# A fourth raw buffer for the second context chunk, and the bias row made one stage earlier

### What does this kernel compute?

```python
x = x + softmax((layernorm(x) @ Wq) @ (ctx @ Wk).T * SCALE, masked) @ (ctx @ Wv) @ Wo   # by head
z = layernorm(x)
light = gelu(rmsnorm(z) * gamma_l @ w1_l.T + b1_l) @ w2_l.T + b2_l
scores = coor_descent(z @ routing_token, n_iters=50, k=576)
chosen = top_k(scores, 512)
heavy = gelu(rmsnorm(z[chosen]) * gamma_h @ w1_h.T + b1_h) @ w2_h.T + b2_h
x = x + light + scatter(heavy, chosen)
```

### What was edited?

The second context chunk (index 1) gets a buffer `raw_3`, which lies over the first half of `qlo`; its load waits for the last scores of the pass before in place of the split of the first chunk, and is issued ahead of the store of the reciprocals of the last block. The copies and the subtraction that make `bias_row` move from the start of the light stage into the last chunk of the projection, TensorE waits for them at the first result tile in place of the first hidden tile, and the queue of the first loads of the light stage (`light.sp`: first z chunks, gammas, biases) is placed one chunk earlier.

```diff
--- before.py
+++ after.py
@@ -106,7 +106,7 @@
 
 
 ORDER = ((True, 0), (True, 1), (False, 0), (True, 2), (False, 1), (True, 3))
-RAW_SLOT = (0, 0, 1, 2, 0, 1)
+RAW_SLOT = (0, 3, 1, 2, 0, 1)
 
 
 def tiles_to(c):
@@ -207,7 +207,7 @@
                 load_x(c + 2)
             if c + 4 < LCHUNKS:
                 load_o(c + 4)
-            if c == LCHUNKS - 2:
+            if c == LCHUNKS - 3:
                 light.sp(sp)
             store_z(c)
 
@@ -391,6 +391,8 @@
         ks = sb("b_ks", [P, HALF, M], F32R)
         vs = sb("b_vs", [P, M // P, HALF, P], F32R)
         qhi = sb("b_qhi", [P, HALF, N], F32R)
+        with ExitStack() as over_qlo:
+            raw_3 = sb("b_raw_3", [P, KT, CH], F32, over_qlo)
         qlo = sb("b_qlo", [P, HALF, N], F32R)
         lowest = sb("b_lowest", [P, 2 * NT, 2])
         sums = sb("b_sums", [P, 2 * NT, 2])
@@ -407,7 +409,7 @@
         with ExitStack() as weighing:
             w_in = sb("b_w_in", [P, KT, 3, HC], F32, weighing)
         mask_add = sb("b_mask_add", [P, 2 * NT, M], BF16)
-        raws = (raw_0, raw_1, raw_2)
+        raws = (raw_0, raw_1, raw_2, raw_3)
         with ExitStack() as later:
             light_ps = later.enter_context(nc.psum_tensor("d_ps", [P, 8, CH], F32))
         with ExitStack() as later:
@@ -423,7 +425,7 @@
         const_ready = sem("const_ready")
         passed = sem("passed")
         w_loaded = sem("w_loaded")
-        raw_loaded = [sem(f"raw_loaded{n}") for n in range(3)]
+        raw_loaded = [sem(f"raw_loaded{n}") for n in range(4)]
         x_hi, x_lo = sem("x_hi"), sem("x_lo")
         tile_done = sem("tile_done")
         tile_hi, tile_lo = sem("tile_hi"), sem("tile_lo")
@@ -548,9 +550,13 @@
                 if c in (2, 3):
 
                     wait_alone(sp, passed, pv_done, RING + it * G)
+                elif c == 1:
+
+                    if it:
+                        sp.wait_ge(scored, it * QK)
                 else:
 
-                    before = {0: -1, 1: 1, 4: 2, 5: 3}[c]
+                    before = {0: -1, 4: 1, 5: 3}[c]
                     wait_alone(sp, passed, x_lo, 1 + it * CHUNKS + before)
                     if c == 5 and it % HALVES == 0:
 
@@ -636,11 +642,11 @@
 
                         sp.wait_ge(piece_stored, 32 * W_PIECES)
                         load_weights(1)
+                    if j == BLOCKS - 1 and it < B * HALVES - 1:
+                        load_chunk(next_b, it + 1, 1)
                     sp.wait_ge(inverted, it * BLOCKS + j + 1)
                     sp.dma_start(r_row[j % 2].rearrange("(p t) -> p t", p=P),
                                  recip[:, j % 2, :]).then_inc(r_out[j % 2], 16)
-                    if j == BLOCKS - 1 and it < B * HALVES - 1:
-                        load_chunk(next_b, it + 1, 1)
                     sp.wait_ge(r_out[j % 2], 16 + it * 8 * 16 + j // 2 * 16 + 16)
 
                     sp.wait_ge(o_scaled, it * BLOCKS + j + 1)
@@ -1263,6 +1269,10 @@
         act.wait_ge(projection.projected, (LCHUNKS - 1) * TILE)
         for n in range(KT):
             turned_hi(act, 0, n)
+        act.wait_ge(b2_loaded, 32)
+        act.wait_ge(bias_made, 1)
+        act.activation(bias_row[0:1, :], b2_in[0:1, :], ACT.Copy).then_inc(bias_made, 1)
+        act.activation(bias_row[32:33, :], b2_in[32:33, :], ACT.Copy).then_inc(bias_made, 1)
 
     def turned_lo(dve, c, n):
         if c == LCHUNKS:
@@ -1279,6 +1289,11 @@
                 dve.wait_ge(small_loaded, 32)
                 dve.wait_ge(projection.projected, (LCHUNKS - 1) * TILE)
             turned_lo(dve, 0, n)
+        if t == 3:
+            dve.wait_ge(b2_loaded, 32)
+            dve.wait_ge(bias_made, 3)
+            dve.tensor_tensor(bias_row[32:33, :], b2_in[32:33, :], f32(bias_row[32:33, :]),
+                              ALU.subtract).then_inc(bias_made, 1)
 
     def turn(pe, c, n):
         if c == LCHUNKS:
@@ -1423,10 +1438,6 @@
             act.activation(e[:, :], above[:, :], ACT.Exp).then_inc(exped, 1)
 
         exponent(0)
-        act.wait_ge(b2_loaded, 32)
-        act.wait_ge(bias_made, 1)
-        act.activation(bias_row[0:1, :], b2_in[0:1, :], ACT.Copy).then_inc(bias_made, 1)
-        act.activation(bias_row[32:33, :], b2_in[32:33, :], ACT.Copy).then_inc(bias_made, 1)
         for c in range(LCHUNKS):
             hidden(c, 0)
             turned_hi(act, c + 1, 0)
@@ -1559,10 +1570,6 @@
                 step(2)
 
         step()
-        dve.wait_ge(b2_loaded, 32)
-        dve.wait_ge(bias_made, 3)
-        dve.tensor_tensor(bias_row[32:33, :], b2_in[32:33, :], f32(bias_row[32:33, :]),
-                          ALU.subtract).then_inc(bias_made, 1)
         for c in range(LCHUNKS + 1):
             before_turned(c)
             after_turned(c)
@@ -1585,6 +1592,9 @@
         def result(c, t):
             if c < 0:
                 return
+            if c == 0 and t == 0:
+                pe.wait_ge(pick_made, 3)
+                pe.wait_ge(bias_made, 4)
             pe.wait_ge(g_is_lo, (c + 1) * ML)
             if c:
 
@@ -1597,8 +1607,6 @@
                       for gg, w in ((g_hi, w2_hi), (g_lo, w2_hi), (g_hi, w2_lo))
                       for m in range(ML)]).then_inc(y_done, 1)
 
-        pe.wait_ge(pick_made, 3)
-        pe.wait_ge(bias_made, 4)
         for c in range(LCHUNKS):
             hidden(c, 0)
             hidden(c, 1)
```

### Where does the old version spend its time?

How to read it: one execution, slowest core, us unless ns; L and a number is a source line. 1 busy time by engine, 2 the same in 40 slices (tenths; PEclk the granted TensorE clock), 3 DMA queues, 4 the chain that set the end, 5 groups by cost and what they waited for, 6 DMA issues and landing times.

```text
span 2564.6 us, 43294 instructions
## 1 busy us (share of the span) xinstructions
PE 2466.4 (96%) x15584; PEld 2194.9 (86%) x15584; DVE 2007.3 (78%) x3842; ACT 1752.4 (68%) x3168; POOL 719.0 (28%) x951
## 2 busy tenths in 40 slices
PE   7999999999999999999999999999999798899997
PEld 6899899889988998899899889988998676688886
DVE  7899799889988997898899889988997695652232
ACT  6788688778877886888588778877886662111110
POOL 1254133304431441144133404331341012330110
PEclk9999999999999999999999999999999899899999
DMA  5123232313232214222231313231227666310100
GB/s 220 44 63 97 100 102 40 110 56 108 40 122 68 57 42 138 82 50 42 99 100 40 109 56 108 41 123 35 55 36 238 216 236 207 125 50 1 50 33 17
DMA packets 119323, 227.97 MB, mean 89 GB/s; under 512 B 33442, under 2 KB 43714, under 8 KB 115012
## 3 DMA queue, kind: packets, MB, share of 16 engines
q1 hardware_dynamic: 98980, 173.73, 22.7%
q0 software_dynamic: 20080, 51.45, 6.6%
q10 hardware_dynamic: 48, 0.02, 0.0%
HBM read 164.14 MB, written 61.00 MB: 88 GB/s over the span
## 4 chain that ended last, share of the span: by engine, by line
PE 85%; DVE 7%; DMA 3%; issue 2%; ACT 2%; POOL 1%; SPq 0%; DVEq 0%; ACTq 0%; POOLq 0%
PE b_ps L1019 18%; PE b_ps L76 17%; PE b_ps L1054 17%; PE b_ps L1039 17%; PE e_ps L76 7%; PE e_ps L1860 7%; DVE b_xs L492 1%; DVE b_probs L864 1%; DVE b_ptlo L877 1%; DMA b_raw<-x 1%; PE d_ps L76 1%; PE b_ps L1004 1%; DMA slots<-pay,place 0%; ACT b_pthi L772 0%; DVE d_least L1485 0%
## 5 line engine op out<-in xcount | busy, mean ns | idle before, releaser
L877 DVE TENSOR_TENSOR b_ptlo<-b_ps,b_pthi 128x512 fp32r<-128x512 f32 x1024 | 658.4, 684 | 101.5 <-ACT b_pthi L772 89.7
L772 ACT ACTIVATE b_pthi<-b_ps 128x512 fp32r<-128x512 f32 x1024 | 594.5, 596 | 147.3 <-PE b_ps L1039 114.3
L1039 PE MATMUL b_ps<-ident,b_probs 128*128 128x128 f32 x4096 | 593.3, 273 | 4.0 <-DVE b_ptlo L877 2.1
L1054 PE MATMUL b_ps<-b_pthi,b_vs 128*128 128x256 f32 x2048 | 589.9, 314 | 6.9 <-DVE b_ptlo L877 6.9
L761 ACT ACTIVATE b_probs<-b_probs,b_lowest 128x1024 f32<-128x1024 f32 x512 | 585.2, 1143 | 4.8 <-DVE b_lowest L864 4.6
L1054 PE MATMUL b_ps<-b_ptlo,b_vs 128*128 128x256 f32 x2048 | 526.3, 282 | 0.0
L1039 PEld LDWEIGHTS b_ps<-ident,b_probs 128*128 128x128 f32 x4096 | 475.2, 140 | 43.1 <-issue 6.9
L1054 PEld LDWEIGHTS b_ps<-b_pthi,b_vs 128*128 128x128 f32 x2048 | 387.5, 189 | 15.1 <-DVE b_ptlo L877 10.1
L1054 PEld LDWEIGHTS b_ps<-b_ptlo,b_vs 128*128 128x128 f32 x2048 | 391.6, 191 | 5.3
L864 DVE CUSTOM_DVE_ANT_0 b_probs<-b_ps,b_mask_add,b_lowest 128x1024 f32<-128x1024 f32 x256 | 327.6, 1280 | 30.6 <-DVE b_lowest L864 28.5
L1019 PE MATMUL b_ps<-b_ks,b_qhi 128*128 128x512 f32 x1024 | 333.3, 407 | 8.2 <-DVE b_lowest L864 8.2
(11 more groups left out here) (182 smaller groups left out, 3706.0 us busy)
## 6 DMA issues: line engine op xcount, KB each, us to landing
b_raw<-ctxT SPq DMA_DIRECT2D x32, 1024.0 KB, 6.0
b_mask_in<-mask SPq DMA_DIRECT2D x64, 256.0 KB, 4.3
b_whi<-w_split SPq DMA_DIRECT2D x7, 1536.0 KB, 11.6
b_wlo<-w_split SPq DMA_DIRECT2D x7, 1536.0 KB, 15.0
w_split<-b_piece_hi POOLq DMA_DIRECT2D x76, 128.0 KB, 2.6
w_split<-b_piece POOLq DMA_DIRECT2D x76, 128.0 KB, 3.3
b_raw<-x SPq DMA_DIRECT2D x8, 1024.0 KB, 8.0
xnT<-b_raw SPq DMA_DIRECT2D x8, 1024.0 KB, 4.6
```

Source lines behind the costliest of these rows:

```text
L772: act.activation(pthi[:, g % RING, :], ps[:, TB + g % TBANKS, :], ACT.Copy).then_inc(pt_hi, 1)
L877: dve.tensor_tensor(ptlo[:, g % RING, :], ps[:, TB + g % TBANKS, :], f32(pthi[:, g % RING, :]), ALU.subtract).then_inc(pt_lo, 1)
L1039: last = pe.transpose(ps[:, TB + g % TBANKS, m * NB + nt * P:m * NB + (nt + 1) * P], probs[:, j % 2 * NT + nt, col:col + P], ident[:, :])
L1054: last = pe.matmul(ps[:, OB, 0:NB], vs[:, 2 * d + m, j % HALF, :], pt[:, v % RING, m * NB:(m + 1) * NB], start=(d == 0 and m == 0 and pt i ...
```

### What were the times without the change?

| | before |
|---|---|
| median of 3 runs | 2569.99 us |
| the profiled execution's own time | 2566.34 us |
| its span | 2564.6 us |
| mean granted TensorE clock | 0.986 |
| TensorE (PE) busy | 2466.4 us, 96% |
| VectorE (DVE) busy | 2007.3 us, 78% |
| ScalarE (ACT) busy | 1752.4 us, 68% |
| GpSimd (POOL) busy | 719.0 us, 28% |
| DMA, mean rate over the span | 89 GB/s |

### Did it help?

Change in run time: -0.65%.

| | before | after |
|---|---|---|
| median | 2567.6 us (5 runs) | 2553.47 us (5 runs) |
| lowest to highest | 2565.1 to 2571.32 us | 2547.21 to 2554.91 us |
| the profiled execution's own time | 2566.34 us | 2548.34 us |
| its span | 2564.6 us | 2546.6 us |
| mean granted TensorE clock | 0.986 | 0.990 |

The ratio is 0.9935, 95% interval 0.9921 to 0.9949: 13 to 20 us faster, 14.1 us by the medians. The profiled pair lies 18.0 us apart, since the profiled execution after is one of the two quick ones of its five. TensorE's busy time fell by 10.3 us although the program gives it exactly the same products: a sign that some of them ran slower before.

What follows compares the result with a forecast made beforehand. TensorE was taken to bound the kernel, 2466.4 us busy in a span of 2564.6 us. 8.5 us for the context chunk plus 4 us for the bias row, 12.5 us, led from 2569.99 to about 2558 us; 2552 to 2565 us in 8 of 10.

Steps and rivals of the forecast that it cites:

- Where the gain comes from: Context-chunk projections before passes: TensorE's stalls behind VectorE's key split, 11.4 us, lie at the first and three later batch-opening passes.
- the moment of the load: At passes that open a batch, the load of x goes out some 2 us earlier and shares its way with one megabyte less.
- The price of a stall: At three later passes that open a batch, most of a 3.06 us TensorE stall goes, three times: about 7.5 us.
- The first pass: TensorE's stall behind the key split at the first pass shrinks, gaining about 1 us.
- The other passes without a stall: Passes other than the first and the three that open a batch show no such stall and gain nothing.
- TensorE's wait of 12.19 us ahead of the light stage: TensorE stands until 2048.78 us, but little of it is worth that: VectorE's routing rounds set the pace behind it.
- The terms of the light stage: Rounds start 1.9 us earlier, earlier loads remove a 2.92 us wait for z, bias subtraction gives back 0.7: about 4 us.
- The way to no gain: GpSimd's mask conversions move earlier, slow VectorE, stalls return, ScalarE's order still binds the light stage's start: about 2568 us.

### Why the time fell by more than forecast

The measured outcome, 14.1 us by the medians (13 to 20 us by the interval), has two causes that add up. With the buffer and its early load alone the kernel took 10.1 us less (2556.81 against 2566.89 us), with the bias part alone 4.4 us less (2562.5 us). The main cause is the early load of the second context chunk: it takes a megabyte out of the way of x where a batch opens, and with that both most of a stall of TensorE of 3.1 us, three times (in the third, fifth and seventh of the eight passes), and a stretch at half clock that mostly followed it. With the own buffer kept and the loads put back at their old times, the gain was gone (ratio 1.0000, within 0.0009). That run put back the load of the second half of x too; that the context chunk's load is the one that counts is read from the traces, where the stall waits for the first half of x and the second leaves behind that, and no run moved it alone.

**Where the gain comes from: right, the moment of the load wrong.** The forecast said that TensorE's waits behind VectorE's key split, 11.4 us in four passes, are what the buffer can reach, by way of an earlier and less crowded load of x. They fell to 4.9 us. The load of x was to go out some 2 us earlier. At the third pass it left only 0.7 us earlier (494.46 instead of 495.17 us) and was worked on from 500.83 instead of 503.25 us, so 1.7 of the 2.4 us came from a shorter way. In that time the path is busy: from 495 to 503 us the rows of 2 us show a DMA share of 0.84 to 1.04 before and 0.84 to 1.05 after, with up to 400 and 402 GB/s, so a megabyte less ahead of x is time. Windows before, then after:

```profile
495.00:497.00 2.00, 2.00 (x11) 1.64 (x10) 0.00 (x0) 0.00 (x0) 0.00 (x0) 1.00 1.03 387
497.00:499.00 2.00, 2.00 (x12) 1.69 (x11) 0.25 (x1) 0.92 (x2) 0.03 (x1) 1.00 0.84 291
499.00:501.00 2.00, 2.00 (x19) 2.00 (x18) 2.00 (x3) 1.96 (x5) 1.43 (x2) 1.00 1.01 355
501.00:503.00 2.00, 2.00 (x19) 2.00 (x18) 0.80 (x2) 1.94 (x4) 0.19 (x1) 1.00 1.04 400
...
495.00:497.00 2.00, 2.00 (x10) 1.66 (x9) 2.00 (x4) 1.78 (x4) 0.83 (x1) 1.00 0.84 258
497.00:499.00 2.00, 2.00 (x11) 1.69 (x11) 0.56 (x1) 0.48 (x2) 0.58 (x2) 1.00 1.04 388
499.00:501.00 2.00, 2.00 (x19) 2.00 (x18) 0.17 (x1) 1.03 (x2) 0.00 (x0) 1.00 1.02 385
501.00:503.00 2.00, 2.00 (x19) 2.00 (x18) 2.00 (x4) 0.60 (x1) 0.13 (x1) 1.00 1.05 402
```

The columns are the length of the stretch, busy time of TensorE, its weight loads, VectorE, ScalarE and GpSimd, the granted clock, the DMA share and GB/s. x took 6.3 to 7.0 us after the change and 7.9 to 8.2 us before; with the buffer alone it took 6.3 us once and 7.4 us twice, and why is open. The Trainium skill, page "DMA: Bandwidth & Descriptors", section "Where 436 GB/s comes from", puts the fabric ceiling at 435 GB/s and the limit for loads from HBM near 358 GB/s; the traces here agree with the ceiling, with 431 GB/s from 16 to 20 us in the kernel after as the highest row, but stand above 358 with the 400 and 402 GB/s just named, and the measurement decides.

**The price of a stall: the step that failed.** The forecast took the three later stalls as their idle time, "about 7.5 us", and put nothing down for what follows. In the four profiles whose stalls were left long, 2.84 to 3.54 us (the kernel before, the bias part alone, the same with late loads, and the own buffer with loads at their old times), ten of twelve were followed by a stretch at a granted clock of 0.50, and the 24 products behind them took 7.05 to 8.50 us instead of 5.7 us; the mean over all twelve is 7.38 us, 1.7 us more for a stall, 5 us for a run. With the stalls shortened to 0.73 to 2.16 us (the kernel after and the buffer alone) one of six was followed by a slow stretch. Filling the stalls with products that nobody reads, waits unchanged, made the kernel 5.9 us faster by the medians, 4.9 us at least by the interval. So the buffer's worth is 4.5 to 6.7 us of idle time at the three later stalls (in its two profiles) plus, by estimate, some 4 us of clock (5 us less 0.8 us, for the one slow stretch in two profiles that was left), 9 to 11 us in all, in line with the 10.1 us measured. The idle time itself was put too high, at 8.5 us with the first pass; that the forecast of 12.5 us in all lies so near the 14.1 us measured is partly luck, since an idle time too long by 2 to 4 us stood against a clock of 4 us left out. The Trainium skill, page "TensorE: Matmul & The Clock Gate", section "HAM oscillation — how this bites in real kernels", says that work behind a wait can start cold and that the loss comes again at each wait; the trace agrees, with 6 us at 0.50 behind one stall of 3.14 us. This was to be had before the run: 5.71, 8.50 and 7.31 us for the same 24 products stood in the chain of waits of the kernel before.

**The first pass: wrong, and small.** A gain of 1 us was expected; its stall went from 2.0 to 2.2 us, and the products behind it began at 26.18 instead of 25.87 us. The load leaves some microseconds earlier, but at the kernel's start the path is full either way: 371 to 431 GB/s from 4 to 20 us in both profiles, and ScalarE begins on the chunk at 18.65 instead of 18.35 us. Here the early load gained only where it moved into time in which the path was free.

**The other passes without a stall: right.** In the profiles the fourth pass takes 53.1 us from its first product to its first scores instead of 53.4 us; no more was there to win.

**TensorE's wait of 12.19 us ahead of the light stage is worth little: right.** With the bias row moved and its loads left late, the wait was gone and the time was the same (2568.0 against 2566.89 us, ratio 0.9998, 0.9988 to 1.0007). The rounds on VectorE set the pace there, and TensorE now waits 14.3 us for VectorE a little later instead.

**The terms of the light stage, about 4 us: right in sum.** Forecast were 1.9 us for VectorE freed of the bias row, 2.9 us for the wait on the first z, less 0.7 us. The bias part alone measured 4.4 us, 2.6 to 7.4 us by the interval. Counted from the projection's second chunk, the rounds began 4.3 us earlier in the profile after, and the tokens' places were ready 4.8 us earlier (196.48 instead of 201.23 us). The earlier loads are a condition of it: without them TensorE waited 3.21 us for the first z. How the 4 us divide between row and loads no run shows.

**The way to no gain: did not come.** By it GpSimd's mask conversions would move earlier and slow VectorE's moments and key split. They did move 2.9 us earlier at the third pass (502.87 instead of 505.77 us) and lay over the key split as before, and the split took 2.82 us in both profiles.

Of the 18.0 us between the two profiled executions, 6.5 us are shorter stalls, 4.4 us the two slow groups, 4.3 us the light stage's earlier rounds. Of the 2.8 us left, 1.1 us is the projection's first eight products, at 0.50 before (3.21 us) and not after (2.11 us), and 1.4 us a scatter of tokens that took 9.32 instead of 10.74 us; neither belongs to the change as far as any run shows.

### What carries over to other kernels?

Price a stall of TensorE by its idle time and by the pace of the same products just behind it; where one group takes 5.7 us in one pass and 8.5 us in another, the clock is part of the price. Move a load out of a crowded stretch rather than only giving it a buffer: the buffer with the loads at their old times was worth nothing here, and at the start of the kernel, where the path is full all the time, even the early load was worth nothing. A long wait of the busiest engine is worth only what the next limit behind it allows, here 4.4 us of 12.2 us, and nothing at all until the loads had moved too.

### What did the runs show of the hardware?

- Stalls of nearly the same length had different consequences: 3.06 us and 2.84 us were followed by full clock, 3.14 us by 6 us at 0.50, and one of only 2.16 us by 2 us at 0.50 between rows at 0.81 and 0.84. The rows of the run with the buffer alone show the last one:

```profile
507.00:509.00 2.00, 1.81 (x6) 1.48 (x7) 1.92 (x4) 0.27 (x1) 1.92 (x2) 0.81 0.16 57
509.00:511.00 2.00, 2.00 (x6) 1.61 (x5) 1.96 (x6) 0.00 (x0) 1.52 (x2) 0.50 0.03 8
511.00:513.00 2.00, 2.00 (x9) 1.56 (x9) 2.00 (x5) 1.19 (x2) 0.00 (x0) 0.84 0.24 66
```

- The Trainium skill, page "TensorE: Matmul & The Clock Gate", section "What's actually happening", says that the number of slow products differs from run to run of one kernel. Only one execution of each kernel has a trace, but the mean granted clock of every execution is on record, and it agrees: of 23 executions of the kernel before, the eight at 0.985 took 2568.02 to 2573.14 us and the three at 0.988 took 2561.75 to 2566.89 us. So part of the spread of one kernel's executions goes with the clock.
- Work that is thrown away can pay: 36 products, 8.7 us of TensorE's time, made the kernel 5.9 us faster, because they lie where it would have stood still.
- Slow products ahead of a wait can cost nothing. In the first pass eight products took 3.17 us in the kernel with filled stalls and 2.26 us in the kernel before, with the same code there; the wait behind them was 0.99 instead of 2.01 us, and TensorE started again at 25.93 and 25.87 us.
